# Attention groups written out, q projected and split earlier, and the feed-forward's first work spread over the last group

**Profile.** How to read it: one execution, slowest core, us unless ns; L and a number is a source line. 1 busy time by engine, 2 the same in 40 slices (tenths; PEclk the granted TensorE clock), 3 DMA queues, 4 the chain that set the end, 5 groups by cost and what they waited for, 6 DMA issues and landing times.

```text
span 1126.6 us, 17959 instructions
## 1 busy us (share of the span) xinstructions
PE 1068.3 (95%) x5078; PEld 900.5 (80%) x5078; DVE 759.6 (67%) x2129; ACT 452.9 (40%) x1066; POOL 415.3 (37%) x305
## 2 busy tenths in 40 slices
PE   7899999999999999999999987869999999999997
PEld 6778887888888888888888766757888788788885
DVE  5787776777777777777777876754655444545656
ACT  4445553554544545554555533331222222222220
POOL 6574454263345253446345312361222213213101
PEclk9799999999999999999999999988999999999999
DMA  7666654555543555544455423321011111102012
GB/s 250 210 212 189 201 152 120 165 171 164 179 136 119 165 164 166 175 146 118 147 173 160 145 93 115 101 80 56 2 38 43 31 31 43 37 19 56 9 74 75
DMA packets 72338, 133.30 MB, mean 118 GB/s; under 512 B 7728, under 2 KB 40496, under 8 KB 72240
## 3 DMA queue, kind: packets, MB, share of 16 engines
q1 hardware_dynamic: 65328, 119.57, 34.3%
q10 hardware_dynamic: 6912, 12.59, 3.7%
HBM read 85.98 MB, written 46.14 MB: 117 GB/s over the span
## 4 chain that ended last, share of the span: by engine, by line
PE 80%; DVE 9%; issue 5%; DMA 2%; ACT 2%; POOL 1%; SPq 0%; DVEq 0%; ACTq 0%; POOLq 0%
PE ps L1105 59%; PE ps L1325 10%; PE ps L1140 9%; DVE turned L872 2%; DVE probs L861 2%; ACT probs L641 1%; POOL raw L509 1%; PE ps L1213 1%; DVE resid L785 1%; DVE stats L764 1%; DMA fraw<-in_w_down 1%; DVE negmax L913 1%; PE ps L1283 0%; DVE wd_hi L802 0%; DMA resid<-in_x_t 0%
## 5 line engine op out<-in xcount | busy, mean ns | idle before, releaser
L485 POOL TENSOR_TENSOR pt_lo<-pt_lo,pt_hi 128x512 fp32r<-128x512 f32 (+1 forms) x128 | 199.8, 1583 | 382.9 <-ACT pt_hi L590 382.9
L641 ACT ACTIVATE probs<-probs,negmax 128x128 f32<-128x128 f32 (+3 forms) x256 | 141.0, 552 | 222.3 <-DVE negmax L913 222.0
L1105 PE MATMUL ps<-xt_hi,wa_hi 128*128 128x512 f32 x512 | 202.9, 396 | 4.1 <-DVE wa_lo L802 4.1
L1105 PE MATMUL ps<-xt_lo,wa_hi 128*128 128x512 f32 x512 | 202.1, 395 | 0.0
L1105 PE MATMUL ps<-xt_hi,wa_lo 128*128 128x512 f32 x512 | 201.4, 393 | 0.0
L509 POOL TENSOR_SCALAR raw<-fraw,nthr 128x512 f32<-128x512 f32 x48 | 78.1, 1635 | 225.6 <-DMA fraw<-in_w_gate 143.0
L872 DVE STREAM_TRANSPOSE turned<-probs 128x256 f32<-128x256 f32 (+1 forms) x384 | 134.4, 381 | 2.2
L1105 PEld LDWEIGHTS ps<-xt_hi,wa_hi 128*128 128x128 f32 x512 | 98.2, 192 | 25.2 <-DVE wa_lo L802 4.2
L1105 PEld LDWEIGHTS ps<-xt_lo,wa_hi 128*128 128x128 f32 x512 | 97.8, 191 | 21.0
L1105 PEld LDWEIGHTS ps<-xt_hi,wa_lo 128*128 128x128 f32 x512 | 97.6, 191 | 20.8
L908 DVE CUSTOM_DVE_ANT_0 probs<-ps,mask 128x256 f32<-128x256 f32 (+2 forms) x192 | 106.0, 555 | 5.1 <-PE ps L1105 4.5
(11 more groups left out here) (121 smaller groups left out, 2102.0 us busy)
## 6 DMA issues: line engine op xcount, KB each, us to landing
aside<-turned SPq DMA_DIRECT2D x64, 640.0 KB, 3.0
pt_lo<-aside SPq DMA_DIRECT2D x256, 160.0 KB, 3.2
resid<-in_x_t SPq DMA_DIRECT2D x16, 256.0 KB, 6.6
raw<-in_w_q SPq DMA_DIRECT2D x16, 256.0 KB, 4.5
fraw<-in_w_up ACTq DMA_DIRECT2D x16, 256.0 KB, 3.2
raw<-in_w_dense SPq DMA_DIRECT2D x16, 256.0 KB, 4.1
fraw<-in_w_gate ACTq DMA_DIRECT2D x16, 256.0 KB, 3.5
resid<-in_x SPq DMA_DIRECT2D x4, 1024.0 KB, 7.7
```

Source lines behind the costliest of these rows:

```text
L485: nc.gpsimd.tensor_tensor(to, to.bitcast(F32), in_quarters(pt_hi[:, :], lo, hi).bitcast(F32), ALU.subtract).then_inc(pt_split, 1)
L641: nc.scalar.activation(t, t, ACT.Exp, bias=negmax[:, n % 2, i:i + 1], scale=SCALE, accum_out=rowsum[:, n % 2, i:i + 1]).then_inc(exp_done, 1)
L1105: last = mm(bank_ap, w, v, start=n == 0, stop=n == len(terms) - 1)
```

**Timings so far.**

- median of three runs: 1128.67 us (1127.63 to 1129.55)
- the profiled execution's own time: 1128.37 us
- its span: 1126.6 us
- TensorE busy, mean granted clock: 1068.3 us (95%), 0.978
- VectorE busy: 759.6 us (67%)
- ScalarE, GpSimd busy: 452.9 us, 415.3 us
- chain that ended last: TensorE 80%, VectorE 9%, issue 5%, DMA 2%, ScalarE 2%, GpSimd 1%

**Computes.**

```python
q = x @ w_q; k, v = split(x @ w_kv)                    # 16 heads of q, 4 groups of k and v
scores = q @ k.T * 128 ** -0.5                          # causal
ctx = softmax(scores) @ v
x = layernorm(x + ctx @ w_dense)
def ternary_quant(w):
    scale = mean(abs(w)) + 1e-8                         # over the whole matrix
    return clip(round(w / scale), -1, 1) * scale
hidden = silu(x @ ternary_quant(W_up).T) * (x @ ternary_quant(W_gate).T)
x = layernorm(x + hidden @ ternary_quant(W_down).T)
```

**Modification.**

1. The loop over the groups is written out on every engine (`for g in range(G)`), and conditions on g are decided when the program is built.
2. TensorE projects q of the next head ahead of the first output tile, ScalarE copies it right behind the exponentials, and VectorE takes its low half amid the divisions and transposes of the softmax, not behind them.
3. Output tiles go by turns to the banks OUT and V; x1's first batch goes to the bank K in the slots 12 and 13, four tiles instead of six.
4. The absolute sums are taken in the first three groups, one tile in every slot; the total, the scales and the first ternary weights, which go to wk, wa and wv, are spread over slots 2 to 15 of the last group, as are the statistics and normalisations of the batches 0 and 1.

```diff
+        up_w = (wk_hi[:], wa_hi[:, 0, :], wv_hi[:], wa_hi[:, 1, :])
+        gate_w = (wk_lo[:], wa_lo[:, 0, :], wv_lo[:], wa_lo[:, 1, :])
+        down_w = (wa_hi[:, 2, :], wa_lo[:, 2, :], wa_hi[:, 3, :], wa_lo[:, 3, :])
+        x1_starts, x1_ends = {12: 0, 13: 2}, {12: 1, 13: 3}
+        stats_slots, norm_slots = {9: 0, 13: 1}, {10: (0, (0, 1)), 11: (0, (2, 3)), 14: (1, (0, 1)), 15: (1, (2, 3))}
+        tern_slots = {11: (0, 1), 12: (2,), 13: (3,), 14: (4, 5), 15: (6, 7)}
+        def tile_banks(t):
+            return OUT_BANK if t % 2 == 0 else V_BANK
-        early_x1 = {10: 0, 11: 1, 12: 2, 13: 3, 14: 4, 15: 5}
-        N_EARLY = len(early_x1)
+        N_EARLY = KT
...
-            return k, slice(b * S, (b + 1) * S), CTX_BANK if m < N_EARLY else X1_BANKS[m % 2]
+            return k, slice(b * S, (b + 1) * S), K_BANK if m < N_EARLY else X1_BANKS[m % 2]
...
# SyncE: loads of the feed-forward's weights in the last group
-                    if n == 3 * ET:
-                        with sp.If(g > G - 2):
-                            sp.wait_ge(abs_done, START + G * 3 * ET)
+                    if n == 0:
+                        if g > G - 2:
+                            sp.wait_ge(abs_done, 3 * N)
                             for m in range(FRAW):
                                 load_ffn(m, m)
+                    if g > G - 2:
+                        for m in tern_loads.get(n, ()):
+                            sp.wait_ge(tern_done, m - FRAW + 1)
+                            load_ffn(m, m)
...
# ScalarE
-            with act.Fori(0, G) as g:
+            for g in range(G):
                 for n in range(N):
-                    if n in early_x1:
-                        with act.If(g > G - 2):
-                            x1_high(early_x1[n])
...
-                    if n < 3 * ET:
-                        which, et = divmod(n, ET)
-                        s = n % FRAW
...
                     if n < N - 1:
                         next_q(g, n)
...
+                    if g < G - 1:
+                        m = g * N + n
+                        act.wait_ge(fraw_landed[m % FRAW], 16 * (m // FRAW + 1))
+                        nc.scalar.activation(fraw[:, m % FRAW, :], fraw[:, m % FRAW, :], ACT.Abs,
+                                             accum_out=abs_part[:, g, n:n + 1]).then_inc(abs_done, 1)
...
# VectorE
             def early_ffn(n):
-                if n in early_x1:
-                    x1_low(early_x1[n])
-                if n in (8, 12):
-                    batch_stats((n - 8) // 4)
-                if n in (9, 13):
-                    batch_normalise((n - 9) // 4, (n - 9) // 4)
-                if n == 12:
-                    dve.wait_ge(abs_added, START + G)
...
-                if n in (14, 15):
-                    first_ternary(2 * (n - 14))
-                    first_ternary(2 * (n - 14) + 1)
+                if n == 2:
+                    dve.wait_ge(abs_done, 3 * N)
+                    nc.vector.tensor_reduce(abs_sum[:, 0:3], abs_part[:], mybir.AxisListType.X,
                                             ALU.add).then_inc(tot_done, 1)
+                if n == HPG:
+                    ffn_scales()
+                if n in stats_slots:
+                    dve.wait_ge(out_added, START + (G - 1) * N + (stats_slots[n] + 1) * QT)
+                    batch_stats(stats_slots[n])
+                if n in norm_slots:
+                    batch, tiles = norm_slots[n]
+                    dve.wait_ge(rstd_done, batch + 1)
+                    for t in tiles:
+                        normalise(batch, t)
+                if n in stats_slots:
+                    batch_aggregate(stats_slots[n])
+                for m in tern_slots.get(n, ()):
+                    first_ternary(m)
...
                     divide(head, par, 2)
                     turn(head, par, 1)
                     reciprocal(head, par, 3)
+                    if n < N - 1 or g < G - 1:
+                        next_q(g, n)
                     turn(head, par, 2)
                     divide(head, par, 3)
                     turn(head, par, 3).then_inc(turn_done, 1)
...
# TensorE
-                    if n in early_x1:
-                        with pe.If(g > G - 2):
-                            pe.wait_ge(ctx_split, START + (G - 1) * N + n - 2)
-                            x1_transpose(early_x1[n])
...
+                    if g > G - 2 and n in x1_starts:
+                        pe.wait_ge(k_split, G * B)
+                        pe.wait_ge(x1t_split, x1_starts[n])
+                        x1_transpose(x1_starts[n])
...
-                    if h >= 2:
-                        out_of_batch_before(2 * (h - 2))
...
                     if n < N - 1:
                         next_q()
...
-                    if n in early_x1:
-                        with pe.If(g > G - 2):
-                            pe.wait_ge(x1t_split, early_x1[n] + 1)
+                    if h >= 2:
+                        out_of_batch_before(2 * (h - 2))
                     if n >= 2:
                         pv(g * N + n - 2, n % 2, g * B + (n - 2) // HPG + 1)
...
+                        if n >= HPG or g:
+                            pe.wait_ge(out_added, START + g * N + (b - 1) * QT)
                         project(V_BANK, wv_hi[:], wv_lo[:], b).then_inc(vt_ready, 1)
...
+                    if g > G - 2 and n in x1_ends:
+                        pe.wait_ge(x1t_split, x1_ends[n])
+                        x1_transpose(x1_ends[n])
```

More of the change, by code:

```diff
@@ L370, in _ @@
             loads = {1: (0, 1), 2: (2, 3), 3: (4,), 6: (5,), 7: (6,), 8: (7,), 9: (8,), 11: (9,)}
+            tern_loads = {11: (3, 4), 12: (5,), 13: (6,), 14: (7,)}
             resid_loads = {1: 0, 2: 1, 5: 2, 9: 3}
-            with sp.Fori(0, G) as g:
+            for g in range(G):
                 def load(m):
@@ L384, in _ @@
                         else:
-                            with sp.If(g < G - 1):
+                            if g < G - 1:
                                 load(m)
                     if n in resid_loads:
-                        with sp.If(g < 1):
+                        if g < 1:
                             b = resid_loads[n]
@@ L512, in early_ffn @@
             def early_ffn(n):
-                if n in (9, 13):
-                    batch_one_over_std((n - 9) // 4)
-                if n == 14:
+                if n == min(tern_slots):
                     pool.wait_ge(step, 4)
-                if n in (14, 15):
-                    for m in (2 * (n - 14), 2 * (n - 14) + 1):
-                        compare_below(m % 2, 0, m, m)
-            with pool.Fori(0, G) as g:
+                for m in tern_slots.get(n, ()):
+                    compare_below(m % 2, 0, m, m)
+                if n in stats_slots:
+                    batch_one_over_std(stats_slots[n])
+            for g in range(G):
                 for n in range(N):
                     if n in first_x:
-                        with pool.If(g < 1):
+                        if g < 1:
                             for m in first_x[n]:
@@ L531, in _ @@
                     if n in then:
-                        with pool.If(g < G - 1):
+                        if g < G - 1:
                             for m in then[n]:
@@ L548, in _ @@
                     else:
-                        with pool.If(g > 0):
+                        if g > 0:
                             pt_low(g * N - 1, 1)
-            for m in (4, 5):
-                compare_below(m % 2, 0, m, m)
+                    if g > G - 2:
+                        early_ffn(n)
             pt_low(G * N - 1, 1)
-            for m in (6, 7):
-                compare_below(m % 2, 0, m, m)
             batch_one_over_std(2)
@@ L575, in _ @@
             copy = nc.scalar.copy
-            for s in (pt_hi_done, ctx_hi, abs_done):
+            for s in (pt_hi_done, ctx_hi):
                 act.sem_inc(s, START)
@@ L605, in load_ffn @@
             def load_ffn(at, n):
-                which, et = divmod(n, ET)
-                act.dma_start(fraw[:, n % FRAW, :], (w_up, w_gate, w_down)[which][at, et]).then_inc(
-                    fraw_landed[n % FRAW], 16)
+                c, et = divmod(n, ET)
+                act.dma_start(fraw[:, (at * N + n) % FRAW, :], (w_up, w_gate, w_down)[at][c, et]).then_inc(
+                    fraw_landed[(at * N + n) % FRAW], 16)
             for n in range(FRAW - 1):
@@ L661, in _ @@
                     else:
-                        with act.If(g < G - 1):
+                        if g < G - 1:
                             next_q(g, n)
+                    if g < G - 1:
+                        m = g * N + n
+                        act.wait_ge(fraw_landed[m % FRAW], 16 * (m // FRAW + 1))
+                        nc.scalar.activation(fraw[:, m % FRAW, :], fraw[:, m % FRAW, :], ACT.Abs,
+                                             accum_out=abs_part[:, g, n:n + 1]).then_inc(abs_done, 1)
```

(80 more changed lines are left out.)

48 lines of the change are left out of this document (10 added, 38 removed).

**Predicted.** The prediction took TensorE to bound the kernel and summed 5 us (loop edges), 5 us (q in the early heads), 18 us (last group and tail) and 4 us (clock) to 32 us less: 1097 us, range 1083 to 1112 us.

**After the run.** Change in run time: -2.2%.

| | before | after |
|---|---|---|
| median | 1128.15 us (1126.22 to 1129.55, 4 runs) | 1102.84 us (1101.43 to 1103.45, 4 runs) |
| span of the profiled execution | 1126.6 us | 1100.5 us |
| TensorE busy | 1068.3 us | 1058.9 us |
| TensorE idle (span less busy) | 58.3 us | 41.6 us |
| mean granted clock | 0.978 | 0.984 |

The ratio is 0.9775, with a 95% interval from 0.9757 to 0.9793: the change takes 25 us. The two traces differ by 26.1 us, 16.7 us of them less idle time and 9.4 us less busy time for the same 5078 matmuls.

A forecast was written before the change was run, and what follows sets the result against it.

The forecast's parts named there:

- The loop's edges: At the three edges of the loop over the groups: writing them out removes TensorE's idle time of 6.0 us, counted as 5 us.
- q's earlier low half in the early heads: Early heads: q's split, two or three microseconds earlier inside the softmax, removes about 5 of 8.4 us of TensorE's waits.
- The last group and its tail: Last group with tail: x1's own bank, earlier ternary weights and normalisations, and moved absolute sums take 18 of 28.4 us idle.
- some new waits: Last group: VectorE's extra work, near 18 us over the last eight heads, brings some new waits; no separate size given.
- just able to carry the work: Last eight heads: VectorE, about a quarter free, some 2.4 us a head, just carries near 18 us of work.
- The clock: Stretches at 600 to 700 and 740 to 780 us: denser TensorE regains about half of 9 us clock cost, 4 us.
- The strongest way to the other side: VectorE falls behind, delaying scores about 0.6 us in each of 64 heads: about 1134 us; chance of slower 0.04.

**Why the prediction was right in its total, and where its steps missed.**

The prediction was 1097 us, with a range from 1083 to 1112 us; the kernel took 1102.84 us, 25 us less than before instead of 32. The main cause is that TensorE, which bounds this kernel, no longer stops in two places: at the three edges of the loop over the groups (with the loop over the groups written out and nothing else the kernel went from 1125.76 to 1115.84 us, 10 us) and in the last group with its tail, which by the traces takes 13.1 us less. It is kept only with other banks for x1 and for every second output tile: with x1 back in the ctx product's bank 9 us were lost again, by the trace in heads 60 and 61, and with one output bank 20 us, over all four groups.

That the total fell into the range is in part luck. Set beside the forecast terms, the traces, 26.1 us apart, have 4 us more at the edges and 3.5 us that no term covered, and 4.5 us less for q, 8.2 us less idle time taken from the last group and 0.7 us less from the clock.

- **The loop's edges: forecast 5 us, measured 9 us at the edges and 10 us for the written-out loop alone.** The direction was right, the forecast about half of it. The prediction took the 6.0 us that TensorE was idle there. The time between score matmuls shows more: the two heads at an edge took 25.2, 23.8 and 23.4 us together, and 21.14 us when written out, so 9.0 us. At the first edge, the one that cost 4.1 us, the granted clock of the window was 0.93 besides: after the stop of 1.9 us some matmuls ran at the lower of its levels (1.2 GHz). The Trainium skill, in "Runtime: NRT & Kernel Launch", section "Instruction fetch mechanics", says that a taken branch to a page that isn't held forces a fetch before the engine goes on, and names unrolling as the way out; the trace agrees in that TensorE stood 1.9 us at such an edge for nothing that the profile shows, and no run here separates the fetch from the branch itself.
- **q's earlier low half in the early heads: forecast 5 us, found 0.5 us.** This step failed. Heads 0 to 8 took 88.7 us before and 88.2 us after, and TensorE's idle time in them didn't fall: it was 9.6 us before and 11.2 us after, while the busy time fell by 2.1 us with the granted clock at 0.92 instead of 0.90. The waits for q fell only from 8.4 to 6.8 us, and a stop of 3.9 us came ahead of head 4. The profile puts that one down to "issue", but VectorE finished the low half of k 0.1 us before the matmul began; k's low half still stands behind the softmax, as it did before, where one wait of 1.9 us was for it. So what was gained by q went in good part to the next result of the same engine. Put back alone, q's place was worth 4 us over the whole kernel, 1.4 us of it in these heads.
- **q's move by itself is no gain.** The prediction took it as free. In the kernel with the loop over the groups written out and everything else in the old order, moving q cost 12.5 us. With q projected first, an output tile stands closer to the one before it, and with one bank it waits for VectorE to add that one. In the kernel after, going back to one bank cost 20 us, with 15.9 us of such waits. Heads 8 to 49 show the two together, with the loop written out in all cases (the first two times with the absolute sums in their old slots): with one bank they took 436.9 us with q late and 442.9 us (444.7 us in the kernel after) with q early; with two banks 436.8 us with q late and 436.0 us with q early. So the second output bank, which the prediction never priced, is what makes q's early place harmless. In the last group moving q alone also lengthened the waits for x1 in the ctx bank, from 9.9 to 15.7 us; how the 12.5 us divide is not shown closer.
- **The last group and its tail: forecast 18 of 28.4 us of idle time, measured 9.8 us.** The direction was right, the size about half: 18.7 us of idle time are left, and with 3.3 us less busy time the stage is 13.1 us shorter. The waits that were named went, as forecast: 12.3 us before the ctx product for x1, which shared its bank, and most of the 7.3 us wait at the end. But 16.5 us of waits for x1's low half came up before x1's own transposes. The prediction had "some new waits" and gave them too little. The first of them stand in heads 60 and 61: VectorE normalises there, then waits for GpSimd's comparison (3.3 us for two) to make the first ternary weights, and starts on head 60's softmax 4 us behind its scores; x1's low half, which comes at the end of that softmax, kept TensorE's next transpose waiting 4.9 us. Another 3.8 us follow a head later, and 7.8 us in the tail, ahead of the transposes of x1's second batch. These two heads took 29.7 us, 2.9 us more than before. With the ternary weights late again they took 27.0 us, but the tail 7.7 us more. So VectorE, which was to be just able to carry the work, was late in this stage.
- **The clock: forecast 4 us.** The granted clock rose from 0.978 to 0.984 of the span, which is 24.8 against 17.6 us of lost clock (span times the missing part), 7 us; some of it lies inside the edges and the last group, so it isn't a term beside them. In the last group and its tail, where the 4 us were forecast, TensorE's busy time fell by 3.3 us, nearly all of it in heads 57 to 60, where the granted clock went from 0.96 to 1.00 and the transposes of two tiles of x1 moved out to later heads. In the tail itself the clock did not rise (0.91 before, 0.90 after), and TensorE's longest stop in it was 7.8 us after 7.3 us before.
- **Two places that the prediction did not name.** 2.5 us came ahead of head 0, where in the profiled execution of before TensorE waited 1.65 us for x's low half and seven of its matmuls then took 0.63 us each instead of 0.40, at the lower level of the clock; all seven other kernels, the one with only the loop over the groups written out included, began head 0 at 14.0 to 14.8 us. Whether that belongs to the looped program or to that one execution is open. And in heads 57 to 60, 8.7 us went, part of the 13.1 us above: 5.3 us of idle time, which the profile of before puts down to q's low half (4.0 us) and to x1's in the ctx bank (2.5 us), and 3.4 us of busy time. 2.4 of them went in the kernel with only the loop over the groups written out (39.7 us), and the last 6.2 us were there (33.5 us) with q put back, with the ternary weights late and with x1 in the ctx bank alike. By elimination they belong to what none of these runs undid, four tiles of x1 instead of six and from slot 12 instead of 10, the normalisations in halves, and the absolute sums gone from this group; with the output bank undone it was 35.3 us. It wasn't shown which. That the waits for q's low half stayed away with q put back, though, shows that something other than q's place took them.

The strongest way to the other side was VectorE falling behind in every head. It did so in the last group, not in the 64 heads: from head 8 to head 60 TensorE was busy for all of 555.05 us, while VectorE was busy for 430.6 us of them.

**What to carry to other kernels.**

Price a loop's edge by the time between the same instruction of neighbouring iterations, not by the idle time of the bounding engine: here it was 9.0 us for three edges where the waits said 6.0. Before moving a result earlier on one engine, list which instructions it brings closer together and which buffer they share; here moving q's projection, which was worth 4 us with two output banks, cost 12.5 us in a kernel with one. And when the wait for one result of an engine is taken away, look at the next result that the same consumer needs from that engine: here the wait for q's low half shrank and one for k's, 3.9 us long, took its place. The gain counts only down to that next result's time, not down to zero.

**What the runs showed of the hardware.**

- One edge of the loop over four groups cost 2.3 to 2.6 us where the clock stayed up, and 4.1 us where it fell behind it. Written out, TensorE ran from head 8 to head 60, 555 us with 2811 matmuls, without a stop.
- Of two engines on one PSUM bank: an output tile held back for an add of 0.69 us stood 0.2 to 2.4 us, in 15 places and 15.9 us together; in one of them, 0.9 us long, the add stood in VectorE's order behind the transposes of the softmax. The Trainium skill, in "PSUM — Partial Sum Buffer", section "Summary: rules for kernel authors", advises to read one bank while TensorE writes a different one; the trace agrees, with 20 us between one output bank and two.
- "issue" in the profile covers more than sequencer time: the 3.9 us ahead of head 4 ended with the low half of k, the second of two results that the head waits for.
